# A graph network's first normalisation transposed once in 32 bits, and four recurrent rounds in the attention's drain

## The chip, the cores and the metric

The kernel runs on one core of one Trainium2 chip. The metric is device time in microseconds of one execution. A core has five engines that run their own instruction streams and wait for one another by semaphores: TensorE (PE, matmuls and transposes into PSUM), VectorE (DVE), ScalarE (ACT), GpSimd (POOL) and SyncE (SP), which here only issues DMAs. Each stream executes in its written order.

## The reference, cut to what matters

64 graphs of 128 nodes with 128 features go through four layers; after each the result is added to its input and normalised over the features. The first two layers are those that the change touches:

```python
def _L0_gnn_ref(h, adj, W, a):          # attention
    Wh = jnp.einsum('bnf,of->bno', h, W)
    e = (Wh @ a1)[:, :, None] + (Wh @ a2)[:, None, :]
    e = jnp.where(e > 0, e, ALPHA * e)
    e = jnp.where(adj == 0, NEG_INF, e)
    return jnp.einsum('bij,bjo->bio', jax.nn.softmax(e, axis=2), Wh)

def _L1_gnn_ref(x, adj, weight, w_ih, w_hh, b_ih, b_hh):   # three recurrent steps
    h = x
    for i in range(3):
        m = jnp.einsum('bnd,de->bne', h, weight[i])
        aggr = jnp.einsum('bst,bsd->btd', (adj != 0).astype(x.dtype), m)
        h = _gru_cell(aggr, h, w_ih, w_hh, b_ih, b_hh)
    return h

x = _layernorm(x + _L0_gnn_ref(x, adj, ...), axis=-1)
x = _layernorm(x + _L1_gnn_ref(x, adj, ...), axis=-1)
x = _layernorm(x + _L2_gnn_ref(x, adj, ...), axis=-1)   # attention again
x = _layernorm(x + _L3_gnn_ref(x, adj, ...), axis=-1)
```

The gates of the recurrent cell are r, z (sigmoid) and n = tanh(i_n + r * h_n); the new state is (1 - z) * n + z * h.

## The kernel before

**Tiling.** The 64 graphs form 16 groups (`NG`) of 4 (`GB`); a group's tile is 128 partitions by 512 columns (`GW`). Two groups, u = 0 and 1, form one of 8 pairs (`PAIRS`), and a pair is what one round of every stage takes. A tensor is node-major (nodes on partitions) or feature-major (features on partitions). To keep near 32-bit exactness with 16-bit matmuls, a value is held as a high and a low 16-bit half: `NP` holds the node-major halves, `TP` the feature-major halves, `HT` the feature-major value in 32 bits. `WK` is working space in 16 slots, `XS` and `Y` are names for some of its slots, `PS` is PSUM with 8 banks.

**First attention.** `attention(G0, ...)` gives each engine a function `round_(i, live)`: in round i pair i gets its scores (`live(0)`), pair i-1 its softmax, its product and its residual sum with statistics (`live(1)`), pair i-2 its normalisation (`live(2)`, VectorE's `ln_norm`, eight instructions at L879), and pair i-3 its way into the other layouts (`live(3)`). Rounds 0 to 3 are written out, 4 to 7 are a loop, and rounds 8 to 10, the drain, are written out again by `drained`, which takes a list of functions to call between them.

The way of the first normalisation into the other layouts, before: ScalarE copies the node-major result to `NP` high (`xh`, L598 like all of ScalarE's copies, behind the softmax of the same round), GpSimd forms `NP` low (`xl`, L1177), TensorE transposes both halves, 16 transposes of 128x128 in 16 bits a pair (L406), ScalarE copies both transposed halves to `TP` (`tev`, L598), and GpSimd adds them to `HT` (L1172). In GpSimd's `first_round` these stand ahead of `ln_rstd`, which VectorE's next normalisation needs (L1158, L1162). VectorE's `ln_norm` may overwrite the slots when GpSimd has read them (`xl`). SyncE stores the normalised x to `X` (L291), and `ln_norm` waits for that too.

**Recurrent stage.** `gru_round(j, ...)` for j = 0 to 25: pair j (of 24, three layers of eight) gets its message `q` (8 matmuls for each group, `PS<-A,NP`), pair j-1 its gates (18 matmuls of 512 columns for each group: `PS<-TP,HW` for the state, `PS<-WK,CW` for the message), pair j-2 its new state. For each of the two groups TensorE's order is q of pair j, then of pair j-1 the state part of n (`hn`, bank 6), r, the message part of n, and z. Before `hn` it waits for `t1` of the group before, which reads bank 6. VectorE's order for each group is: new state `h` of pair j-2 (L999, waits for GpSimd's `zd`), `ql`, the low half of the message of pair j (L1004), the low half `hl` of the new state (L1009), `t1` (L839) and `t2` (L1017) of pair j-1. GpSimd forms, for each group, the difference `d` (L1187) and the product `zd` (L1190). SyncE then brings the new state's halves to `NP` by DMA transposes (L257) for the layers after the first.

In the drain, round 0 stands behind the attention's round 8 and round 1 behind round 9; round 2 follows round 10 in a loop. GpSimd's recurrent rounds all stand behind its round 10 of the attention.

Of the kernel before, what the change touches and what calls it, by code (L numbers as in the profile page):

```python
# [39 lines left out]
NP_READY = 8 * PAIRS  # L40
# [4 lines left out]
def graph_kernel(nc, x, adj, W0, a0, wl, w_ih, w_hh, b_ih, b_hh, W2, a2, k0, k1, k2, k3, bias3, out):  # L45
    with ExitStack() as ctx:
# [123 lines left out]
        G0 = sems("g0", "e wh pt pv small leaky gmx nmx exp ptev whev rden xh xl tev ht" + TAIL)  # L170
# [53 lines left out]
        def gru_pipelined(eng, body, norm_step):  # L224
# [11 lines left out]
            with eng.Fori(1, PAIRS // 2 + 1) as i:  # L236
                for h in range(2):
                    body(i * 2 + h, h, lambda k: True, kinds=True)
# [25 lines left out]
        def _(eng):  # L264
# [4 lines left out]
            for h in range(2):  # L269
                for u in range(2):  # L270
                    eng.sem_inc(s_np[h][u], NP_READY)
# [14 lines left out]
            for S in (G0, G2):  # L286
                with eng.Fori(0, PAIRS) as i:
                    for u in range(2):
                        g = i * 2 + u
                        eng.wait_ge(S["norm"], at(g))  # L290
                        eng.dma_start(X[:, g], b4(XS[0][u])).then_inc(S["xc"][0][u], 16)  # L291
                if S is G0:
                    state_transposes(eng)
                    with eng.Fori(0, PAIRS // 2) as i:
                        for h in range(2):
                            for u in range(2):
                                g = i * 4 + (2 * h + u)
                                eng.wait_ge(L1["norm"], at(g))
                                eng.dma_start(X[:, g], b4(second_new(h, u))).then_inc(L1["xc"][h][u], 16)
# [16 lines left out]
        def _(eng):  # L316
# [55 lines left out]
            def attention(S, G, masked, evacuated, first):  # L372
                lag = 3 if first else 4

                def round_(i, live):
# [19 lines left out]
                    if live(lag):  # L395
                        for u in range(2):
# [103 lines left out]
            pipelined(eng, PAIRS, 3, attention(G0, 0, Z0, "tev", True), (gru_0, gru_1))  # L500
# [761 lines left out]
```

## Time and profile before

| | us |
|---|---|
| median of 3 runs | 622.66 (622.06 to 623.17) |
| profiled execution, device time | 622.17 |
| its span, first to last instruction | 620.3 |
| TensorE busy | 470.9 (76%) |
| VectorE busy | 502.6 (81%) |
| ScalarE busy | 425.4 (69%) |
| GpSimd busy | 313.9 (51%) |

The page divides the span into 40 slices, from which the stages can be told; the rows further down come from views of shorter stretches. Rows of a timeline give start, length, engine, line, operation, output and inputs, how many instructions were merged, and in brackets how long the engine stood idle ahead of the row and what ended that. Matmul ends are modelled, so neighbouring rows of TensorE may overlap by a few tenths. The first attention runs from about 57 to 153, the recurrent stage without a break from 177 to about 316, then it drains into the third layer.

### The profile page before, as it was taken

The page shows a single profiled execution, that of the slowest core. Times are in us where ns is not written, and L with a number is a line of the kernel's source. Part 1 is how long each engine was busy: PE and PEld are TensorE (multiplying, and loading weights), DVE is VectorE, ACT ScalarE, POOL GpSimd, SP SyncE. Part 2 cuts the span into 40 slices and gives each one's busy share as a digit, 9 for nine tenths or more (in the row PEclk, how much of TensorE's full clock was granted, in tenths as well). Part 3 has the DMA queues.
Part 4 walks back from the last instruction along what each step waited for, and adds up shares of the span by engine and source line. Part 5 has one row for each costly group of instructions (what it writes and reads, how often), then busy time and mean ns, then how long its engine had stood idle before and what let it go on. Part 6 is the DMA issues. An engine that isn't in the chain of part 4 may idle for free.

```text
span 620.3 us, 12834 instructions
## 1 busy us (share of the span) xinstructions
PE 470.9 (76%) x3339; PEld 320.1 (52%) x3339; DVE 502.6 (81%) x1199; ACT 425.4 (69%) x988; POOL 313.9 (51%) x304
## 2 busy tenths in 40 slices
PE   2667899966799999999998778734887874547762
PEld 1455687755345555555454444322666763447752
DVE  0697699998578888888899999883478889898882
ACT  2475788795478887767664878676596778436774
POOL 1121055655466656566666655651036544646672
PEclk9756898996899999999999999965898989669885
DMA  6490001010013232323210001002000011011223
GB/s 158 125 288 24 1 36 69 35 68 34 35 35 69 51 68 51 69 51 66 52 34 1 35 35 51 35 34 85 3 2 36 35 46 56 34 52 51 68 85 88
DMA packets 69643, 34.88 MB, mean 56 GB/s; under 512 B 37344, under 2 KB 63456, under 8 KB 69600
## 3 DMA queue, kind: packets, MB, share of 16 engines
q1 hardware_dynamic: 66048, 33.56, 19.9%
q10 hardware_dynamic: 3552, 0.79, 0.6%
q8 instruction: 20, 0.33, 0.2%
q14 instruction: 23, 0.19, 0.1%
HBM read 9.18 MB, written 4.19 MB: 22 GB/s over the span
## 4 chain that ended last, share of the span: by engine, by line
DVE 34%; PE 31%; issue 9%; ACT 8%; POOL 6%; DVEq 1%; ACTq 0%; POOLq 0%
PE PS L318 30%; DVE WK L879 7%; DVE WK L839 5%; DVE stats L849 4%; POOL ipow L1158 3%; DVE HT L999 2%; DVE stats L1033 2%; ACT TP L598 2%; DVE gmx L942 2%; ACT WK L782 2%; DVE HT L1029 2%; DVE NP L1031 2%; DVE TP L1041 1%; ACT WK L672 1%; ACT WK L598 1%
## 5 line engine op out<-in xcount | busy, mean ns | idle before, releaser
L318 PE MATMUL PS<-TP,HW 128*128 (+1 forms) x432 | 111.3, 385 | 11.0 <-DVE WK L839 9.6
L1158 POOL TENSOR_TENSOR ipow<-pvar,half 128x8 f32<-128x8 f32 x32 | 55.5, 1734 | 120.9 <-DVE pvar L839 120.9
L318 PE MATMUL PS<-WK,CW 128*128 128x512 f16 x432 | 110.1, 382 | 0.0
L1187 POOL TENSOR_TENSOR WK<-HT,WK 128x512 f32<-128x512 f32 x48 | 61.1, 1272 | 59.2 <-ACT WK L712 57.3
L598 ACT ACTIVATE WK<-PS 128x512 f32<-128x512 f32 (+1 forms) x144 | 78.0, 596 | 16.0 <-PE PS L318 16.0
L1190 POOL TENSOR_TENSOR WK<-WK 128x512 f32<-128x512 f32 x48 | 74.9, 1560 | 3.8
L1009 DVE TENSOR_TENSOR TP<-HT,TP (+1 forms) x48 | 57.3, 1194 | 20.1 <-ACT TP L598 19.0
L318 PEld LDWEIGHTS PS<-WK,CW 128*128 128x128 f16 (+1 forms) x432 | 42.6, 99 | 52.0 <-issue 1.9
L328 PE MATMUL PS<-idf,WK 128*128 128x128 f32 x192 | 39.4, 349 | 39.2 <-DVE TP L1041 27.8
L318 PEld LDWEIGHTS PS<-TP,HW 128*128 128x128 f16 x432 | 41.0, 99 | 52.6 <-issue 9.1
L879 DVE TENSOR_SCALAR WK<-WK,mean,rstd 128x128 f32<-128x128 f32 x128 | 58.5, 526 | 4.9 <-POOL rstd L1162 2.9
L672 ACT ACTIVATE WK<-WK,nmx 128x128 f32<-128x128 f32 x128 | 49.4, 388 | 17.0 <-DVE nmx L948 17.0
L318 PE MATMUL PS<-WK 128*128 128x128 f32 x256 | 41.4, 328 | 20.4 <-ACT WK L598 20.4
L733 ACT ACTIVATE WK<-PS,brz 128x512 f32<-128x512 f32 x48 | 32.8, 683 | 32.7 <-PE PS L318 32.7
L328 PEld LDWEIGHTS PS<-idf,WK 128*128 128x128 f32 x192 | 27.9, 179 | 48.1 <-issue 40.4
L318 PEld LDWEIGHTS PS<-WK 128*128 128x128 f32 x256 | 38.1, 236 | 22.8 <-ACT WK L598 22.8
L598 ACT ACTIVATE TP<-HT (+1 forms) x48 | 30.1, 628 | 28.5 <-DVE HT L999 27.6
L999 DVE TENSOR_TENSOR HT<-WK 128x512 f32 (+1 forms) x48 | 37.4, 779 | 6.8 <-POOL WK L1190 6.8
L849 DVE BATCH_NORM_STATS2 stats<-WK 128x6 f32<-128x128 f32 x192 | 39.2, 274 | 0.0
L598 ACT ACTIVATE TP<-PS 128x512 f16<-128x512 f32 (+3 forms) x48 | 33.7, 735 | 6.0 <-PE PS L328 5.7
L839 DVE SCALAR_TENSOR_TENSOR WK<-PS,bhn,WK 128x512 f32<-128x512 f32 x48 | 35.5, 739 | 1.7 <-ACT WK L721 1.7
L782 ACT ACTIVATE WK<-WK,shift,rstd 128x128 f32<-128x128 f32 x64 | 25.5, 481 | 16.5 <-POOL shift L1165 16.5
(116 smaller groups left out, 1079.4 us busy)
## 6 DMA issues: line engine op xcount, KB each, us to landing
X<-WK SPq DMA_DIRECT2D x48, 256.0 KB, 2.3
WK<-in_adj_dram SPq DMA_DIRECT2D x16, 256.0 KB, 4.3
X<-in_x_dram SPq DMA_DIRECT2D x16, 256.0 KB, 4.5
out_dram<-WK SPq DMA_DIRECT2D x16, 256.0 KB, 2.3
NP<-TP SPq DMA_TRANSPOSE x32, 3.0
NP<-in_L_gnn_w_ih_dram ACTq DMA_DIRECT2D x1, 192.0 KB, 2.6
NP<-in_L_gnn_w_hh_dram ACTq DMA_DIRECT2D x1, 192.0 KB, 2.7
NP<-in_L_gnn_weight_dram ACTq DMA_DIRECT2D x1, 192.0 KB, 2.9
```

What stands on the lines that cost most here:

```text
L318: return eng.matmul(o, lhsT, rhs, start=start, stop=stop, skip_group_check=True)
L328: last = eng.transpose(PS[:, bank, cols(b)], slot[:, cols(b)], idf[:])
L598: return eng.activation(o, i, ACT.Copy, scale=scale)
L672: last = eng.activation(WK[:, 6 + u, cols(b)], WK[:, 4 + u, cols(b)], ACT.Exp, bias=nmx[:, k:k + 1], scale=1.0 / WS, accum_out=den[:, k:k ...
L839: return eng.scalar_tensor_tensor(out=o, in0=a, scalar=s, in1=b, op0=op0, op1=op1)
L849: last = eng.bn_stats(stats[:, h, u * GB + b, :], ln_slots(S, h)[1][u][:, cols(b)])
L879: last = eng.tensor_scalar(XS[0][u][:, cols(b)], Y[0][u][:, cols(b)], mean[:, 0, k:k + 1], rstd[:, 0, k:k + 1], ALU.subtract, ALU.mult)
L999: tt(HT[:, g, :], WK[:, 6 + u, :], WK[:, 10 + u, :], ALU.add).then_inc(GR["h"], 1)
L1009: tt(TP[:, g, 1, :], HT[:, g, :], TP[:, g, 0, :], ALU.subtract).then_inc(GR["hl"], 1)
L1158: tt(ipow[:, h, :], pvar[:, h, :], half[:], ALU.pow).then_inc(S["pw"], 1)
L1187: tt(WK[:, 10 + u, :], HT[:, g, :], WK[:, 6 + u, :], ALU.subtract).then_inc(GR["d"], 1)
L1190: tt(WK[:, 10 + u, :], WK[:, 10 + u, :], WK[:, 4 + u, :], ALU.mult).then_inc(GR["zd"], 1)
```

## The change

**The first normalisation's layouts.** TensorE now transposes the node-major 32-bit result itself (`x_transpose`, 8 transposes of 128x128 a pair). ScalarE copies the transposed tile twice, in 32 bits to `HT` and in 16 bits to `TP` high (`tev`); GpSimd subtracts to get `TP` low (`tl`, in the place of the addition to `HT`). The node-major halves come from `TP` by a DMA transpose on SyncE's queue, the one that the later layers use, now called for all 48 (`state_transpose`); for the first 16 they are issued between the stores of x, four groups behind. `xh` and `xl` are gone, and `ln_norm` now waits for TensorE's transposes of the pair before.

**The first recurrent rounds.** Rounds 0 and 1 stand behind the attention's round 8, round 2 behind round 9, round 3 behind round 10, and the loop begins with round 4. GpSimd does its recurrent round 0 between the attention's rounds 9 and 10. ScalarE's `Square` of rounds 2 to 9, which counts edge kinds, writes the slot of z and not a slot that the attention still uses, and z waits for it.

```diff
-            return [lambda j=j: body(j, j, lambda k: k <= j) for j in range(2)]
+            return [lambda j=j: body(j, j % 2, lambda k: k <= j, kinds=j >= 2) for j in range(4)]
...
+        def state_transpose(eng, k):
+            h, u, g = k // 2 % 2, k % 2, k % NG
+            if k >= 4:
+                eng.wait_ge(s_np[h][u], k // 4 * 16)
+            if k < NG:
+                eng.wait_ge(G0["tl"], at(g))
+            else:
+                eng.wait_ge(GR["hl"], at(k - NG) + NG)
+            eng.dma_start_transpose(NP[:, g].rearrange("p s (b n) -> p (s b) n", b=GB),
+                                    TP[:, g].rearrange("p s n -> p (s n)")).then_inc(s_np[h][u], 16)
...
+            for g in range(NG + 4):
+                if g < NG:
+                    eng.wait_ge(G0["norm"], at(g))
+                    eng.dma_start(X[:, g], b4(XS[0][g % 2])).then_inc(G0["xc"][0][g % 2], 16)
+                if g >= 4:
+                    state_transpose(eng, g - 4)
+            for k in range(NG, LAYERS * NG):
+                state_transpose(eng, k)
...
-                            if first:
-                                eng.wait_ge(S["xl"], at(g))
-                                bank = PS[:, 2 + u, :].bitcast(F16)
-                                for s in range(2):
-                                    for b in range(GB):
-                                        last = eng.transpose(bank[:, s * GW + b * P:s * GW + (b + 1) * P],
-                                                             NP[:, g, s, cols(b)], idh[:])
-                            else:
-                                eng.wait_ge(S["norm"], at(g))
-                                last = x_transpose(XS[0][u], 2 + u)
-                            last.then_inc(S["tr"], 1)
+                            eng.wait_ge(S["norm"], at(g))
+                            x_transpose(XS[0][u], 2 + u).then_inc(S["tr"], 1)
...
-            def gru_1():
-                eng.wait_ge(G0["y"], ALL)
-                eng.wait_ge(G0["tev"], at(3))
-                gru_first(gru_round)[1]()
-            def gru_0():
-                eng.wait_ge(G0["leaky"], ALL)
-                gru_first(gru_round)[0]()
+            def gru_0_1():
+                eng.wait_ge(G0["leaky"], ALL)
+                first_rounds[0]()
+                eng.wait_ge(G0["y"], ALL)
+                eng.wait_ge(G0["tl"], at(1))
+                first_rounds[1]()
+            def gru_2():
+                eng.wait_ge(G0["tl"], at(3))
+                first_rounds[2]()
-            pipelined(eng, PAIRS, 3, attention(G0, 0, Z0, "tev", True), (gru_0, gru_1))
-            eng.wait_ge(G0["tev"], ALL)
+            pipelined(eng, PAIRS, 3, attention(G0, 0, Z0, "tev", True), (gru_0_1, gru_2))
+            eng.wait_ge(G0["tl"], at(5))
+            first_rounds[3]()
+            eng.wait_ge(G0["tl"], ALL)
...
-                            copy(TP[:, g].rearrange("p s n -> p (s n)"), PS[:, 2 + u, :].bitcast(F16)).then_inc(S["tev"], 1)
+                            copy(HT[:, g, :], PS[:, 2 + u, :])
+                            copy(TP[:, g, 0, :], PS[:, 2 + u, :]).then_inc(S["tev"], 1)
-                            copy(NP[:, g, 0, :], XS[0][u]).then_inc(S["xh"], 1)
-                        eng.activation(Y[0][u], CT[:, g, :], ACT.Square, bias=mhalf[:, 0:1],
+                        eng.wait_ge(GR["zd"], at((j - 1) * 2 + u, 2))
+                        eng.activation(WK[:, 4 + u, :], CT[:, g, :], ACT.Square, bias=mhalf[:, 0:1],
+                        if kinds:
+                            eng.wait_ge(GR["kq"], at((j - 2) * 2 + u))
...
-                            eng.wait_ge(S["xl"], at((i - 2) * 2 + 1, 2))
+                            eng.wait_ge(S["tr"], at((i - 2) * 2 + 1, 2))
                             ln_norm(S, i - 2)
...
-                        tt(HT[:, g, :], TP[:, g, 0, :], TP[:, g, 1, :], ALU.add).then_inc(G0["ht"], 1)
-                        tt(NP[:, g, 1, :], XS[0][u], NP[:, g, 0, :], ALU.subtract).then_inc(G0["xl"], 1)
+                        tt(TP[:, g, 1, :], HT[:, g, :], TP[:, g, 0, :], ALU.subtract).then_inc(G0["tl"], 1)
-            pipelined(eng, PAIRS, 3, first_round)
-            with eng.Fori(0, LAST_ROUND - 1) as j:
+            pipelined(eng, PAIRS, 3, first_round, (lambda: None, lambda: gru_round(0)))
+            with eng.Fori(1, LAST_ROUND - 1) as j:
                 gru_round(j)
```

The pieces follow the file: SyncE, TensorE's attention, TensorE's drain, ScalarE, VectorE, GpSimd. ScalarE and VectorE get their rounds 0 to 3 in the same places as TensorE.

What stands in a row on TensorE in the drain, before, from the transposes of pair 6 (`PS<-idh,NP`) over recurrent round 1 (`PS<-A,NP` is a message, `TP,HW` and `WK,CW` are gates, twice) to the transposes of pair 7:

```order
L406 MATMUL PS<-idh,NP 128x128 x16
L318 MATMUL PS<-A,NP 128x128 x8
L318 MATMUL PS<-TP,HW 128x512 x6
L318 MATMUL PS<-WK,CW 128x512 x6
L318 MATMUL PS<-TP,HW 128x512 x3
L318 MATMUL PS<-WK,CW 128x512 x3
L318 MATMUL PS<-A,NP 128x128 x8
L318 MATMUL PS<-TP,HW 128x512 x6
L318 MATMUL PS<-WK,CW 128x512 x6
L318 MATMUL PS<-TP,HW 128x512 x3
L318 MATMUL PS<-WK,CW 128x512 x3
L406 MATMUL PS<-idh,NP 128x128 x16
```

And now, again from the transposes of pair 6 (`PS<-idf,WK`, in 32 bits) to those of pair 7:

```order
L333 MATMUL PS<-idf,WK 128x128 x8
L323 MATMUL PS<-A,NP 128x128 x8
L323 MATMUL PS<-TP,HW 128x512 x6
L323 MATMUL PS<-WK,CW 128x512 x6
L323 MATMUL PS<-TP,HW 128x512 x3
L323 MATMUL PS<-WK,CW 128x512 x3
L323 MATMUL PS<-A,NP 128x128 x8
L323 MATMUL PS<-TP,HW 128x512 x6
L323 MATMUL PS<-WK,CW 128x512 x6
L323 MATMUL PS<-TP,HW 128x512 x3
L323 MATMUL PS<-WK,CW 128x512 x3
L333 MATMUL PS<-idf,WK 128x128 x8
```

The rows between the two transposes are round 1 before and round 2 now; round 1 has moved ahead of the transposes of pair 6.

On GpSimd, before, from the addition of pair 5 (`HT<-TP`) to the end of its attention rounds (`ipow` and `rstd` are pair 7's):

```order
L1172 TENSOR_TENSOR HT<-TP 128x512 x2
L1177 TENSOR_TENSOR NP<-WK,NP 128x512 x2
L1158 TENSOR_TENSOR ipow<-pvar,half 128x8
L1162 TENSOR_TENSOR rstd<-ipow,rootp 128x8
L1172 TENSOR_TENSOR HT<-TP 128x512 x2
L1177 TENSOR_TENSOR NP<-WK,NP 128x512 x2
L1172 TENSOR_TENSOR HT<-TP 128x512 x2
L1193 UNCONDITIONAL_BRANCH
```

And now, from the subtraction of pair 5 (`TP<-HT,TP`), with the recurrent differences (`WK<-HT,WK`) and products (`WK<-WK`) of pair 0:

```order
L1184 TENSOR_TENSOR TP<-HT,TP 128x512 x2
L1170 TENSOR_TENSOR ipow<-pvar,half 128x8
L1174 TENSOR_TENSOR rstd<-ipow,rootp 128x8
L1184 TENSOR_TENSOR TP<-HT,TP 128x512 x2
L1194 TENSOR_TENSOR WK<-HT,WK 128x512
L1197 TENSOR_TENSOR WK<-WK 128x512
L1194 TENSOR_TENSOR WK<-HT,WK 128x512
L1197 TENSOR_TENSOR WK<-WK 128x512
L1184 TENSOR_TENSOR TP<-HT,TP 128x512 x2
L1200 UNCONDITIONAL_BRANCH
```

The recurrent round of pair 0 has moved ahead of the last attention work of GpSimd, that of pair 7; the loop behind the branch begins with pair 1.

## Rows read from the trace of the kernel before

**Rows 1.** Busy us (and instructions) of PE, PEld, DVE, ACT, POOL; granted clock; DMA

```profile
144.50:169.30 24.80, 15.78 (x103) 8.88 (x100) 17.93 (x45) 12.77 (x18) 11.21 (x11) 0.78 0.12 43
177.02:185.87 8.85, 8.83 (x52) 4.51 (x53) 7.74 (x11) 7.26 (x15) 5.50 (x4) 1.00 0.32 61
185.87:315.70 129.83, 128.58 (x755) 65.95 (x756) 114.22 (x146) 97.55 (x172) 83.14 (x59) 1.00 0.31 59
```

**Rows 2.** Timeline of VectorE, one round of the first attention (start, us)

```profile
109.15 1.29 DVE L938 TENSOR_TENSOR WK<-PS,WK 128x512 f32<-128x512 f32 x2
...
111.66 0.60 DVE L948 TENSOR_SCALAR nmx<-gmx 128x8 f32<-128x8 f32 x1
112.17 3.04 DVE L879 TENSOR_SCALAR WK<-WK,mean,rstd 128x128 f32<-128x128 f32 x8
...
120.19 1.29 DVE L938 TENSOR_TENSOR WK<-PS,WK 128x512 f32<-128x512 f32 x2 [0.49 <-issue]
```

**Rows 3.** Timeline of VectorE in round 2 of the first attention

```profile
80.73 0.17 DVE L948 TENSOR_SCALAR nmx<-gmx 128x8 f32<-128x8 f32 x1
80.85 2.14 DVE L879 TENSOR_SCALAR WK<-WK,mean,rstd 128x128 f32<-128x128 f32 x8
```

**Rows 4.** Timeline of GpSimd in the round of rows 2

```profile
109.19 1.65 POOL L1158 TENSOR_TENSOR ipow<-pvar,half 128x8 f32<-128x8 f32 x1 [1.16 <-DVE pvar L839]
...
111.08 2.27 POOL L1172 TENSOR_TENSOR HT<-TP  x2
```

**Rows 5.** Timeline of TensorE: transposes of the first attention, and of the third layer's

```profile
108.36 1.11 PE L406 MATMUL PS<-idh,NP 128*128 128x128 f16 x8 [0.19 <-issue]
...
472.98 1.04 PE L328 MATMUL PS<-idf,WK 128*128 128x128 f32 x8
```

**Rows 6.** Timeline of TensorE in the drain and recurrent rounds 1 and 2

```profile
153.29 1.01 PE L318 MATMUL PS<-A,NP 128*128 128x128 f16 x8 [2.17 <-DVE WK L1004]
154.10 2.77 PE L318 MATMUL PS<-TP,HW 128*128 128x512 f16 x6
156.66 2.62 PE L318 MATMUL PS<-WK,CW 128*128 128x512 f16 x6
...
162.03 1.46 PE L318 MATMUL PS<-TP,HW 128*128 128x512 f16 x6 [1.02 <-DVE WK L839]
...
165.91 1.06 PE L406 MATMUL PS<-idh,NP 128*128 128x128 f16 x16
169.28 1.37 PE L318 MATMUL PS<-A,NP 128*128 x8 [2.31 <-ACT TP L598]
170.69 2.42 PE L318 MATMUL PS<-TP,HW 128*128 x6
...
177.02 1.47 PE L318 MATMUL PS<-TP,HW 128*128 x6 [0.88 <-DVE WK L839]
```

**Rows 7.** Timeline of GpSimd in the drain

```profile
167.79 2.25 POOL L1172 TENSOR_TENSOR HT<-TP 128x512 f32<-128x512 f16 x2 [6.54 <-ACT TP L598]
170.01 1.26 POOL L1187 TENSOR_TENSOR WK<-HT,WK 128x512 f32<-128x512 f32 x1
171.35 1.27 POOL L1190 TENSOR_TENSOR WK<-WK 128x512 f32<-128x512 f32 x1
```

**Rows 8.** Timeline of VectorE in recurrent round 2, first group: h and t1

```profile
172.76 1.64 DVE L999 TENSOR_TENSOR HT<-WK 128x512 f32 x1 [6.39 <-POOL WK L1190]
...
176.01 0.74 DVE L839 SCALAR_TENSOR_TENSOR WK<-PS,bhn,WK 128x512 f32<-128x512 f32 x1
```

**Rows 9.** VectorE's L879 in 141 to 149, ns minimum/median/maximum, first and last start

```profile
L879 DVE TENSOR_SCALAR WK<-WK,mean,rstd x8: 331/333/1303, 143.4 to 146.8; 128x128 f32<-128x128 f32 x8
```

**Rows 10.** TensorE by microsecond: length, busy (instructions), granted clock, DMA

```profile
168.00:169.00 1.00, 0.00 (x0) 1.00 0.00 0
...
170.00:171.00 1.00, 0.96 (x6) 0.50 0.00 0
```

**Rows 11.** The page's DMA issues, KB each, us to landing

```profile
X<-WK SPq DMA_DIRECT2D x48, 256.0 KB, 2.3
...
NP<-TP SPq DMA_TRANSPOSE x32, 3.0
```

More of the change, by code:

```diff
@@ L169, in graph_kernel @@
         I = sems("in", "a1 z0 z2 cat kt kev xs tr xth xtl")
-        G0 = sems("g0", "e wh pt pv small leaky gmx nmx exp ptev whev rden xh xl tev ht" + TAIL)
+        G0 = sems("g0", "e wh pt pv small leaky gmx nmx exp ptev whev rden tev tl" + TAIL)
         GR = sems("gr", "kq q rg zg hn gi r z qh ql hh hl t1 t2 n d zd h")
@@ L234, in with_norm @@
                 norm_step(p, p % 2, 1 - u, lambda k: 0 <= p - k < PAIRS)
-            with eng.Fori(1, PAIRS // 2 + 1) as i:
+            with eng.Fori(2, PAIRS // 2 + 1) as i:
                 for h in range(2):
@@ L285, in _ @@
                         eng.dma_start(X[:, g], xg[g]).then_inc(s_x[h][u], 16)
-            for S in (G0, G2):
-                with eng.Fori(0, PAIRS) as i:
-                    for u in range(2):
-                        g = i * 2 + u
-                        eng.wait_ge(S["norm"], at(g))
[L291 to L299, printed above, removed]
+            for g in range(NG + 4):
[6 more added lines that the diff above has]
+                state_transpose(eng, k)
+            with eng.Fori(0, PAIRS // 2) as i:
+                for h in range(2):
+                    for u in range(2):
+                        g = i * 4 + (2 * h + u)
+                        eng.wait_ge(L1["norm"], at(g))
+                        eng.dma_start(X[:, g], b4(second_new(h, u))).then_inc(L1["xc"][h][u], 16)
+            with eng.Fori(0, PAIRS) as i:
+                for u in range(2):
+                    g = i * 2 + u
+                    eng.wait_ge(G2["norm"], at(g))
+                    eng.dma_start(X[:, g], b4(XS[0][u])).then_inc(G2["xc"][0][u], 16)
             with eng.Fori(0, PAIRS // 2) as i:
@@ L589, in _ @@
             credit(eng, I, "cat xth z0")
[L590 removed]
+            credit(eng, G0, "small exp ptev whev tev")
             credit(eng, GR, "r z qh hh n kq")
@@ L674, in round_ @@
                             last.then_inc(S["exp"], 1)
-                    if first and live(2):
-                        for u in range(2):
-                            g = (i - 2) * 2 + u
-                            eng.wait_ge(S["norm"], at(g))
-                            copy(NP[:, g, 0, :], XS[0][u]).then_inc(S["xh"], 1)
                     if first and live(0):
@@ L765, in norm_step, with gru_0_1 @@
                     hi_part()
-            def gru_0():
+            first_rounds = gru_first(gru_round)
+            def gru_0_1():
                 eng.preload_act_table(ACT.Sigmoid)
-                gru_first(gru_round)[0]()
-            pipelined(eng, PAIRS, 3, attention(G0, True), (gru_0, gru_first(gru_round)[1]))
+                first_rounds[0]()
+                first_rounds[1]()
+            pipelined(eng, PAIRS, 3, attention(G0, True), (gru_0_1, first_rounds[2]))
+            first_rounds[3]()
             gru_pipelined(eng, gru_round, norm_step)
@@ L1043, in _, with gru_0_1 @@
             eng.wait_ge(I["tr"], ALL)
-            pipelined(eng, PAIRS, 3, attention(G0, True), gru_first(gru_round))
+            first_rounds = gru_first(gru_round)
+            def gru_0_1():
+                first_rounds[0]()
+                first_rounds[1]()
+            pipelined(eng, PAIRS, 3, attention(G0, True), (gru_0_1, first_rounds[2]))
+            first_rounds[3]()
             gru_pipelined(eng, gru_round, norm_step)
@@ L1140, in _ @@
             credit(eng, I, "xs")
-            credit(eng, G0, "pw rstd xl ht")
+            credit(eng, G0, "pw rstd tl")
             credit(eng, GR, "d zd")
@@ L1171, in first_round @@
                         eng.wait_ge(G0["tev"], at(g))
-                        tt(HT[:, g, :], TP[:, g, 0, :], TP[:, g, 1, :], ALU.add).then_inc(G0["ht"], 1)
-                if live(2):
-                    for u in range(2):
-                        g = (i - 2) * 2 + u
-                        eng.wait_ge(G0["xh"], at(g))
-                        tt(NP[:, g, 1, :], XS[0][u], NP[:, g, 0, :], ALU.subtract).then_inc(G0["xl"], 1)
+                        tt(TP[:, g, 1, :], HT[:, g, :], TP[:, g, 0, :], ALU.subtract).then_inc(G0["tl"], 1)
                 if live(1):
```

14 lines of the change are left out of this document (1 added, 13 removed).

## Prediction

> **What bounds the kernel now.** I read the stages first (busy time by stretch), then one round of the first attention on VectorE and GpSimd, then the stretch where the attention drains into the recurrent stage, engine by engine.
>
> The recurrent stage is bound by TensorE. From 185.87 to 315.70 it works 128.58 of 129.83 us, and one round (two graph groups, 52 matmuls) takes 8.85 us [rows 1]. So what enters that stage late is not made up: whenever the first unbroken round starts later, the end is later by as much.
>
> The first attention is bound by VectorE. One round there, from the maximum of pair 5 to that of pair 6, takes 120.19 - 109.15 = 11.04 us [rows 2], and nearly all of it is VectorE's own chain. GpSimd costs VectorE time too: nmx takes 0.60 us and the eight normalising instructions 3.04 us while GpSimd forms HT (111.08 to 113.35) [rows 2, 4], against 0.17 and 2.14 us in an early round without that work [rows 3]. That is 1.3 us a round.
>
> Between the two stages nothing is full: in 144.50 to 169.30 TensorE works 15.78 of 24.80 us at a mean granted clock of 0.78 [rows 1].
>
> **The chain that sets the start of the recurrent stage.** Before, TensorE's transposes of pair 7 start at 165.91; then come ScalarE's copies; GpSimd's HT from 167.79; GpSimd's difference and product for pair 0 (170.01 and 171.35); VectorE's new state h at 172.76, held by GpSimd until 174.40; then ql, the low half, and t1 at 176.01; and this releases TensorE at 177.02 [rows 6, 7, 8]. From first transpose to release: 177.02 - 165.91 = 11.1 us. The important point is that GpSimd and VectorE execute in order: h waits for the product, the product stands behind the attention's work, and t1, which TensorE waits for (it frees bank 6), stands behind h.
>
> **The change part by part.**
>
> *Steady attention rounds.* TensorE loses 16 transposes of 16 bits a pair (two groups of 8 at 1.11 us) and gains 8 of 32 bits; the third layer's attention has the same eight in 1.04 us [rows 5]. So -1.2 us a round on an engine that isn't the bound. ScalarE loses two copies and splits the evacuation in two, GpSimd loses one of its two big additions: also off the path. The new low-half subtraction stands where HT stood, behind rstd, so VectorE still loses its 1.3 us. The new wait of VectorE's normalisation for the transposes (before: for GpSimd) holds back everything behind it on VectorE (residual sums, statistics), but TensorE's transposes of the pair before end some 5 us ahead of it (109.47 against 112.17 in the round shown, before the 2.2 us become 1.0 and before the copy of 1 us ahead of them on ScalarE goes) [rows 2, 5]. I take 0 for these rounds; bounds -1 and +2 us over all of them.
>
> *SyncE's queue.* Each store of x now has a 16-bit DMA transpose behind it: 3.0 us to landing against 2.3 for a store [rows 11]. So a store that stands behind one lands at most 5.3 us after it could be issued, and its slot is rewritten a round (10.5 us) later: some 5 us of cover. Without it VectorE's normalisation would wait for the store. 0, and a rival below.
>
> *Drain, up to round 1.* GpSimd's 16-bit halves are gone. One of the eight normalising instructions for pair 6 took 1.30 us instead of 0.33 for one of them [rows 9]: -1.0 us on VectorE, and TensorE's round 1 waits for VectorE there (it starts at 153.29) [rows 6]. In round 1 TensorE waits 1.02 us at 162.03 for t1, which was late because ScalarE stood in the copy of pair 7 first [rows 6]. That copy is gone, and the normalisation of pair 7 now stands behind the round: -1.0. So the transposes of pair 6, which now come right behind round 1, start at 165.91 - 2.0 = 163.9.
>
> *Round 2.* The order has the same chain with pair 6 in place of pair 7: transposes, ScalarE's copies (two of 512 for each group instead of one of 1024), GpSimd's subtraction, difference and product of pair 0, h, t1. The normalisation of pair 7 stands on VectorE meanwhile, one instruction passing at the end of each GpSimd instruction, and is through at about +7 us, when the product is ready. So release at 163.9 + 11.1 = 175.0, 2.0 us earlier than before. TensorE's own work up to there (1.0 transposes, half a round 4.4, messages 0.5) ends at 169.9: it stands 5.1 us.
>
> *Round 3, the added piece.* Before, this place was already running unbroken. Now the transposes of pair 7 stand behind round 2 on TensorE, the subtraction of pair 7 stands on GpSimd ahead of the difference and product of pair 1, and h of pair 1 stands on VectorE ahead of the t1 that TensorE needs in round 3. The chain is paid a second time: 11.1 us from the transposes, in which TensorE has 1.0 + 4.4 + 0.5 = 6.0 us to do. It stands 5.1 us more.
>
> *Clock.* A wait of 2.3 us ahead of 169.28 brought the granted clock to 0.50 (1.2 GHz) [rows 6, 10]; matmuls then ran at half speed to 173.11 (2.42 us for six instead of 1.47), and from 153.29 to 159.28 (2.77 and 2.62) [rows 6]. Half of these stretches is lost: 1.9 and 3.0 us. I take 2.4 for each of the two new waits of 5.1 us, 0 as the lower bound since after 1.02 and 0.88 us of idle time six matmuls took 1.46 and 1.47 [rows 6].
>
> *The sum.* Release in round 2 at 175.0; gates of that half 3.9 + 2.4 give the transposes of pair 7 at 181.3; +11.1 is the release in round 3 at 192.4; +3.9 + 2.4 gives the end of round 3 at 198.7. Before, the end of round 3 is 177.02 + 8.85 + 3.9 = 189.8. From there on both run the same TensorE-bound rounds, so +8.9 us, on the profiled 622.17 us (span 620.3 and 1.9 around it; the median 622.66 is 0.5 above): **631.0 us.** Bounds: without any clock loss and with h not held by GpSimd in either chain (1.0 each, 1.64 against 0.68), 189.8 becomes 191.9, so 624.3; with 3.0 us at both waits and h one GpSimd instruction later (1.3), 201.2, so 633.6.
>
> **Rivals.**
>
> *A, the clock holds.* Two waits, but the granted clock stays up: 8.9 - 4.8 = +4.1, 626.3 us. Against it: rows 6 and 10. The Trainium skill's page "TensorE: Matmul & The Clock Gate", section "HAM oscillation", says that a kernel whose waits are long enough pays the slow clock anew behind each of them, at half of the throttled time; by that rule both waits cost, and this rival falls.
>
> *B, the second wait doesn't stand (the other side).* If the chain behind pair 7 is hidden under TensorE's own 6.0 us, only the 2.0 us gained and the 1.0 us of transposes remain: 621.2 us, or 623.6 with one clock drop. It decides at a chain of 6.0 us from transposes to release. Against it: GpSimd's part alone (two subtractions 2.26, difference 1.27, product 1.27) is 4.8, ScalarE's copies ahead of it 1.9, VectorE's work from h to the end of t1 4.0, or 3.0 if h isn't held [rows 7, 8].
>
> *C, GpSimd leaves VectorE's way.* If the new subtraction landed behind the normalisation, 1.3 us for each of rounds 3 to 7 come back: -6.5, 624.5 us. It needs the copies to end over 1.2 us later than rstd; they get earlier. The Trainium skill's page "SBUF — State Buffer", section "SBUF: two separate sides", makes the shared port an exclusive lock for the whole instruction, whoever starts first: by it the new subtraction holds VectorE as HT did, unless it moves in time. The 1.30 us of rows 9 agree.
>
> *D, stores late.* A transpose ahead of a store on SyncE's queue holds back the next normalisation. Each us is paid in six rounds: with 1 us, 637 us. The cover of some 5 us speaks against it.
>
> **How the numbers follow.** Forecast 0.64, A 0.14, B 0.10, C 0.05, D 0.07. Forecast, A and part of C fill 624.5 to 633.8; outside lie B, D and some of C's spread. About 0.2%, 1.2 us, is what a measurement can tell from no change. Faster by that (B without a clock drop): 0.06; within it (the rest of B, some of C): 0.08; slower: 0.86.
>
> **What would show it.** In the trace of the changed kernel: attention rounds still 10.5 to 11 us on VectorE; TensorE idle about 5 us twice between 165 and 195, each ended by VectorE's t1, with GpSimd's subtraction of pair 6 and of pair 7 just ahead of the difference; granted clock 0.5 behind each; 8.85 us a round from then on. Wrong if the second wait is under 2 us, if the attention rounds change by over 0.5 us each, or if recurrent rounds past the fourth still wait.

## The result and the profile after

The changed kernel takes 629.08 us in the median of 4 runs (627.01 to 630.45), the kernel before 622.36 (4 runs, 620.97 to 623.17). The ratio is 1.0099 with a 95% interval of 1.0077 to 1.0121: **slower by 6.7 us**, 1.9 us less than the forecast of 631.0 and inside its range. The profiled execution took 629.74 us with a span of 628.0 us, against 622.17 and 620.3 before, so the two traces differ by 7.6 us in device time and 7.7 in span, a little more than the medians.

Where it went can be read from TensorE in the drain. This is its timeline in the changed kernel, cut to the rows that answer [rows 6] (start, length, engine, line, operation, in brackets the idle time ahead of the row and what ended it):

```profile
152.50 1.01 PE L323 MATMUL PS<-A,NP 128*128 128x128 f16 x8 [9.36 <-DVE WK L1009]
...
163.95 1.04 PE L333 MATMUL PS<-idf,WK 128*128 128x128 f32 x8
...
175.09 2.72 PE L323 MATMUL PS<-TP,HW 128*128 128x512 f16 x6 [5.32 <-DVE WK L844]
...
180.74 1.04 PE L333 MATMUL PS<-idf,WK 128*128 128x128 f32 x8
...
191.76 2.72 PE L323 MATMUL PS<-TP,HW 128*128 128x512 f16 x6 [5.21 <-DVE WK L844]
...
197.61 0.61 PE L323 MATMUL PS<-A,NP 128*128 x8
```

Round 1 starts at 152.50, 0.8 us earlier than in [rows 6]; the 9.36 us ahead of it are no new loss, since the transposes of pair 6, which stood there, now stand behind the round. Then TensorE stands 5.32 and 5.21 us, each time until VectorE's `t1` (L844) frees bank 6, and each time 11.1 or 11.0 us after it transposed a pair (163.95 to 175.09, 180.74 to 191.76). Round 3 ends at 197.61; before it ended at 177.02 + 8.85 + 3.9 = 189.8.

The same stretch as windows, first of the changed kernel, then of the kernel before (length, busy us and instructions of PE, PEld, DVE, ACT and POOL, granted clock, DMA share, GB/s), each from the start of round 1 to the end of round 3:

```profile
152.50:197.61 45.11, 34.58 (x173) 16.87 (x174) 27.05 (x35) 22.43 (x42) 19.29 (x16) 0.79 0.34 69
```

```profile
153.29:189.80 36.51, 32.24 (x173) 16.06 (x174) 24.30 (x34) 21.57 (x38) 21.14 (x18) 0.88 0.16 37
```

It grew by 45.11 - 36.51 = 8.6 us. TensorE's idle time went from 4.27 to 10.53 us (+6.26), and its busy time from 32.24 to 34.58 (+2.34) for as many instructions, since the mean granted clock fell from 0.88 to 0.79. Less the 0.8 us of the earlier start, this is +7.8 us, and the spans differ by 7.7. So in these two traces nothing is left for the other stages to explain. The recurrent rounds behind it ran as before, 119.48 of 120.24 us busy at clock 1.00, as in [rows 1]; here are a window of them, and a row of the chain of work that ended last, in which a round stands as 8.84 us of TensorE:

```profile
202.76:323.00 120.24, 119.48 (x702) 61.35 (x702) 105.97 (x136) 89.69 (x158) 77.14 (x55) 1.00 0.32 59
```

```profile
202.76 8.84 PE PS L323 x52
```

What made the waits long stands on GpSimd and VectorE. GpSimd's timeline:

```profile
165.89 2.38 POOL L1184 TENSOR_TENSOR TP<-HT,TP 128x512 f16<-128x512 f32 x2 [12.14 <-ACT TP L600]
168.24 1.26 POOL L1194 TENSOR_TENSOR WK<-HT,WK 128x512 f32<-128x512 f32 x1
169.58 1.26 POOL L1197 TENSOR_TENSOR WK<-WK 128x512 f32<-128x512 f32 x1
...
182.68 2.27 POOL L1184 TENSOR_TENSOR TP<-HT,TP 128x512 f16<-128x512 f32 x2 [8.94 <-ACT TP L600]
184.91 1.27 POOL L1194 TENSOR_TENSOR WK<-HT,WK 128x512 f32<-128x512 f32 x1
186.25 1.26 POOL L1197 TENSOR_TENSOR WK<-WK 128x512 f32<-128x512 f32 x1
```

VectorE's timeline at the same two places:

```profile
165.03 5.89 DVE L884 TENSOR_SCALAR WK<-WK,mean,rstd 128x128 f32<-128x128 f32 x8 [0.62 <-PE PS L333]
170.87 1.73 DVE L1004 TENSOR_TENSOR HT<-WK 128x512 f32<-128x512 f32 x1
...
174.21 0.74 DVE L844 SCALAR_TENSOR_TENSOR WK<-PS,bhn,WK 128x512 f32<-128x512 f32 x1
...
187.55 1.74 DVE L1004 TENSOR_TENSOR HT<-WK 128x512 f32<-128x512 f32 x1 [6.35 <-POOL WK L1197]
...
190.88 0.74 DVE L844 SCALAR_TENSOR_TENSOR WK<-PS,bhn,WK 128x512 f32<-128x512 f32 x1
```

Read both together: the subtraction (L1184) waits for ScalarE's copy of the transposed pair; difference (L1194) and product (L1197) stand behind it; VectorE's `h` (L1004) follows the product, and `t1` (L844) stands 3.3 us further down on VectorE. That is the chain of [rows 7, 8], paid twice. In the first of the two, VectorE's own queue holds `h` just as long: the normalisation of pair 7 (L884) ends at 170.92, the product at 170.84.

The attention's rounds didn't move: GpSimd's subtraction starts at 111.11 with `rstd` just ahead of it, as the addition did in [rows 4], and VectorE's round is still 120.23 - 109.03 = 11.2 us (11.04 before) with 0.76 and 3.05 us where [rows 2] have 0.60 and 3.04:

```profile
109.03 1.29 DVE L943 TENSOR_TENSOR WK<-PS,WK 128x512 f32<-128x512 f32 x2
...
111.54 0.76 DVE L953 TENSOR_SCALAR nmx<-gmx 128x8 f32<-128x8 f32 x1
112.21 3.05 DVE L884 TENSOR_SCALAR WK<-WK,mean,rstd 128x128 f32<-128x128 f32 x8
...
120.23 1.29 DVE L943 TENSOR_TENSOR WK<-PS,WK 128x512 f32<-128x512 f32 x2 [0.49 <-issue]
```

### The profile page after: what moved, and what is told of

Read it like the earlier page. It is cut to its first block, busy times and chain, and to the rows that moved or that the text cites. A ratio compares the mean times of both kernels' runs of the same rounds, so it can differ in the third digit from the quotient of the medians.

```text
span 628.0 us, 12490 instructions
## 1 busy us (share of the span) xinstructions
PE 465.1 (74%) x3275; PEld 312.3 (50%) x3275; DVE 502.0 (80%) x1199; ACT 417.6 (67%) x988; POOL 295.5 (47%) x288
## 4 chain that ended last, share of the span: by engine, by line
DVE 34%; PE 31%; issue 8%; ACT 8%; POOL 5%; DVEq 1%; ACTq 0%; POOLq 0%
PE PS L323 30%; DVE WK L884 7%; DVE WK L844 5%; DVE stats L854 4%; POOL ipow L1170 3%; DVE HT L1004 2%; ACT TP L600 2%; DVE stats L1038 2%; DVE gmx L947 2%; ACT WK L787 2%; ACT WK L600 2%; DVE HT L1034 1%; DVE NP L1036 1%; DVE TP L1046 1%; ACT WK L675 1%
## 5 line engine op out<-in xcount | busy, mean ns | idle before, releaser
L323 PE MATMUL PS<-TP,HW 128*128 (+1 forms) x432 | 112.8, 389 | 18.7 <-DVE WK L844 17.5
L323 PE MATMUL PS<-WK,CW 128*128 128x512 f16 x432 | 112.6, 389 | 0.0
L1194 POOL TENSOR_TENSOR WK<-HT,WK 128x512 f32<-128x512 f32 x48 | 61.1, 1274 | 57.6 <-ACT WK L710 55.7
L333 PE MATMUL PS<-idf,WK 128*128 128x128 f32 x256 | 51.1, 347 | 39.6 <-DVE TP L1046 27.1
L1197 POOL TENSOR_TENSOR WK<-WK 128x512 f32<-128x512 f32 x48 | 74.5, 1551 | 3.8
L333 PEld LDWEIGHTS PS<-idf,WK 128*128 128x128 f32 x256 | 37.4, 179 | 49.9 <-issue 41.0
L884 DVE TENSOR_SCALAR WK<-WK,mean,rstd 128x128 f32<-128x128 f32 x128 | 57.6, 519 | 4.7 <-POOL rstd L1174 2.9
L734 ACT ACTIVATE WK<-PS,brz 128x512 f32<-128x512 f32 x48 | 32.8, 684 | 33.6 <-PE PS L323 33.4
L323 PE MATMUL PS<-WK 128*128 128x128 f32 x256 | 38.0, 310 | 22.9 <-ACT WK L600 22.9
L323 PEld LDWEIGHTS PS<-WK 128*128 128x128 f32 x256 | 34.9, 218 | 26.3 <-ACT WK L600 26.3
L1004 DVE TENSOR_TENSOR HT<-WK 128x512 f32 (+1 forms) x48 | 38.5, 802 | 6.7 <-POOL WK L1197 6.7
L844 DVE SCALAR_TENSOR_TENSOR WK<-PS,bhn,WK 128x512 f32<-128x512 f32 x48 | 35.5, 740 | 7.8 <-ACT WK L719 7.8
L719 ACT ACTIVATE WK<-PS,brz 128x512 f32<-128x512 f32 x48 | 32.7, 682 | 11.8 <-PE PS L323 10.2
L323 PE MATMUL PS<-A,NP 128*128 (+1 forms) x384 | 29.5, 221 | 9.4 <-DVE WK L1009 9.4
```

Of the source, the lines that this page charges most:

```text
L323: return eng.matmul(o, lhsT, rhs, start=start, stop=stop, skip_group_check=True)
L333: last = eng.transpose(PS[:, bank, cols(b)], slot[:, cols(b)], idf[:])
L844: return eng.scalar_tensor_tensor(out=o, in0=a, scalar=s, in1=b, op0=op0, op1=op1)
L884: last = eng.tensor_scalar(XS[0][u][:, cols(b)], Y[0][u][:, cols(b)], mean[:, 0, k:k + 1], rstd[:, 0, k:k + 1], ALU.subtract, ALU.mult)
L1004: tt(HT[:, g, :], WK[:, 6 + u, :], WK[:, 10 + u, :], ALU.add).then_inc(GR["h"], 1)
L1194: tt(WK[:, 10 + u, :], HT[:, g, :], WK[:, 6 + u, :], ALU.subtract).then_inc(GR["d"], 1)
```

## The experiments

**The theory:** the time is lost to the chain (transposes, copies, GpSimd's subtraction, difference and product, `h`, `t1`) that stands a second time ahead of a round, and to TensorE's clock behind the two waits. **The rivals:** the new layouts themselves cost it (32-bit transposes, DMA transposes in the stores' queue), or GpSimd's place beside VectorE, or TensorE's idle time alone without the clock. The diffs are against the changed kernel, that of e2 against the kernel before. Each kernel is compared with the kernel before on its own chip (medians 623.19 us for e1 to e4, 623.49 for e5 to e7). Since the kernel before differs by up to 1.1 us between these sets of runs (622.36 for the change), a difference to the change's 629.08 is good to about 1 us only.

| kernel | median us | ratio to before | 95% interval |
|---|---|---|---|
| the change | 629.08 | 1.0099 | 1.0077 to 1.0121 |
| e1, layouts alone | 620.39 | 0.9936 | 0.9911 to 0.9961 |
| e2, order alone | 633.45 | 1.0148 | 1.0102 to 1.0193 |
| e3, pair 7's subtraction behind round 1 | 624.7 | 1.0009 | 0.9984 to 1.0034 |
| e4, round 1 back, 2 and 3 behind the attention | 615.79 | 0.9863 | 0.9818 to 0.9907 |
| e5, both waits filled with matmuls | 625.4 | 1.0041 | 1.0022 to 1.006 |
| e6, subtraction behind the normalisation | 622.73 | 0.9985 | 0.9968 to 1.0001 |
| e7, e4 and e6 together | 607.07 | 0.9744 | 0.9712 to 0.9777 |

### e1: the new layouts with the old places of the rounds

```diff
-            return [lambda j=j: body(j, j % 2, lambda k: k <= j, kinds=j >= 2) for j in range(4)]
+            return [lambda j=j: body(j, j % 2, lambda k: k <= j, kinds=j >= 2) for j in range(2)]
...
-            pipelined(eng, PAIRS, 3, attention(G0, 0, Z0, "tev", True), (gru_0_1, gru_2))
-            eng.wait_ge(G0["tl"], at(5))
-            first_rounds[3]()
+            pipelined(eng, PAIRS, 3, attention(G0, 0, Z0, "tev", True), (gru_0, gru_1))
```

(GpSimd's recurrent rounds go back behind its round 10 in the same way.)

> The new layouts (32-bit transposes, HT and TP from one tile, node-major halves by DMA) with the old places of the recurrent rounds: 0 behind round 8, 1 behind round 9, the rest behind round 10, GpSimd's all behind round 10. Chain theory (the loss is GpSimd's in-order work, paid twice): the chain from the transposes of pair 7 to the release is paid once and starts some 2 us earlier than before, so about 620.4 us, 2 us under before. Layout theory (the 32-bit transposes or the 16 more DMA transposes cost the time): most of the 6.7 us stays, 626 to 629 us.

Measured: 620.39 us, faster than before. So the layouts aren't what costs; alone they gain. The time came out as expected, but not all of the working did. TensorE's timeline around the single chain:

```profile
163.91 1.04 PE L333 MATMUL PS<-idf,WK 128*128 128x128 f32 x8
168.80 1.20 PE L323 MATMUL PS<-A,NP 128*128 x8 [3.85 <-POOL TP L1173]
...
176.07 1.46 PE L323 MATMUL PS<-TP,HW 128*128 x6
```

The transposes come at 163.91, 2.0 us earlier than in [rows 6]. But the matmuls that the expected release at about 175.0 (163.91 and a chain of 11.1) was to free start at 176.07 with no wait ahead of them. Before the loop TensorE waits for all of GpSimd's subtractions, to 168.80, and its own work from there is what ends last. VectorE's `h` wasn't held by GpSimd either, as the rows of VectorE and of GpSimd show:

```profile
170.82 0.69 DVE L998 TENSOR_TENSOR HT<-WK 128x512 f32 x1 [6.46 <-POOL WK L1186]
```

```profile
171.61 1.27 POOL L1183 TENSOR_TENSOR WK<-HT,WK 128x512 f32<-128x512 f32 x1 [0.93 <-DVE HT L998]
```

GpSimd had nothing to run at that moment. The bracket names `h`, but in the kernel this difference waits for the new-state gate `n` of its own group, and ScalarE's tanh for it (L706) runs from 170.61 to 171.32, behind its copy (170.12) of the message that TensorE had started only at 168.80. On the trace 1.0 us is gained at this place (176.07 against 177.02), and the profiled executions differ by 1.1 (621.05 against 622.17); the medians differ by 2.8. What of that belongs to the layouts beyond 1.0 us isn't settled.

### e2: the new places of the rounds with the old layouts

```diff
-            pipelined(eng, PAIRS, 3, attention(G0, 0, Z0, "tev", True), (gru_0, gru_1))
+            pipelined(eng, PAIRS, 3, attention(G0, 0, Z0, "tev", True), (gru_0_1, gru_2))
+            eng.wait_ge(G0["tev"], at(5))
+            first_rounds[3]()
             eng.wait_ge(G0["tev"], ALL)
```

(together with the four first rounds, and GpSimd's, VectorE's and ScalarE's edits for them)

> The old layouts with the new places of the rounds (0 and 1 behind round 8, 2 behind 9, 3 behind 10, GpSimd's round 0 between 9 and 10). Chain theory: two waits of TensorE in rounds 2 and 3, the first longer than in the changed kernel since GpSimd also has the low half of pair 7 ahead of the difference: 631 to 635 us. Layout theory: the order alone costs nothing, 620 to 623 us.

Measured: 633.45 us, more than the whole change. The order alone costs some 10 us, of which the layouts give a part back. TensorE's two waits in this kernel:

```profile
178.13 2.72 PE L318 MATMUL PS<-TP,HW 128*128 128x512 f16 x6 [7.49 <-DVE WK L853]
...
194.66 2.72 PE L318 MATMUL PS<-TP,HW 128*128 128x512 f16 x6 [5.12 <-DVE WK L853]
```

The first is 2.2 us longer than with the new layouts. GpSimd's timeline tells why: its work ahead of the difference (L1208) has the low halves `xl` in it (L1198), which the new layouts don't need.

```profile
166.68 2.42 POOL L1193 TENSOR_TENSOR HT<-TP 128x512 f32<-128x512 f16 x2 [10.73 <-ACT TP L605]
169.06 2.27 POOL L1198 TENSOR_TENSOR NP<-WK,NP 128x512 f16<-128x512 f32 x2
171.29 1.26 POOL L1208 TENSOR_TENSOR WK<-HT,WK 128x512 f32<-128x512 f32 x1
```

### e3: the second chain taken apart on GpSimd

```diff
-            pipelined(eng, PAIRS, 3, first_round, (lambda: None, lambda: gru_round(0)))
-            with eng.Fori(1, LAST_ROUND - 1) as j:
+            filled(eng, PAIRS, 3, first_round)
+            first_round(PAIRS, lambda k: k >= 1)
+            first_round(PAIRS + 1, lambda k: k >= 2)
+            gru_round(0)
+            gru_round(1)
+            first_round(PAIRS + 2, lambda k: k >= 3)
+            with eng.Fori(2, LAST_ROUND - 1) as j:
```

Only GpSimd's order changes: the subtraction of pair 7 stands behind its recurrent round 1, so the difference and product of pair 1 no longer wait for the transposes of pair 7.

> The changed kernel with one move on GpSimd: the last subtraction (pair 7) stands behind recurrent round 1 instead of ahead of it; TensorE, VectorE and ScalarE as in the changed kernel. Chain theory: the wait in round 3 falls from 5.2 to about 1 us and the clock stays up behind it, 622 to 625 us. If that wait came from elsewhere (transposes on TensorE, ScalarE's copies), it stays over 4 us and the time at 628 to 630 us.

Measured: 624.7 us, 4.4 below the change. TensorE's two waits now:

```profile
175.10 2.72 PE L323 MATMUL PS<-TP,HW 128*128 128x512 f16 x6 [5.32 <-DVE WK L844]
...
181.75 1.04 PE L333 MATMUL PS<-idf,WK 128*128 128x128 f32 x8
...
188.39 1.46 PE L323 MATMUL PS<-TP,HW 128*128 128x512 f16 x6 [0.82 <-DVE WK L844]
```

The first wait is untouched at 5.32 us, the second falls from 5.21 to 0.82, and the six matmuls behind it run at full speed (1.46 us, not 2.72). So 4.4 of the 5.2 us of the second wait came from the place of the subtraction in GpSimd's order. Behind the first wait the clock costs more than in the change, although the wait is the same: from the release to the next transposes (175.10 to 181.75) it takes 6.65 us and not 5.65.

### e4: both chains taken apart

```diff
-            pipelined(eng, PAIRS, 3, attention(G0, 0, Z0, "tev", True), (gru_0_1, gru_2))
+            pipelined(eng, PAIRS, 3, attention(G0, 0, Z0, "tev", True), (gru_0, gru_1))
+            eng.wait_ge(G0["tl"], at(3))
+            first_rounds[2]()
             eng.wait_ge(G0["tl"], at(5))
             first_rounds[3]()
```

Round 1 goes back behind the attention's round 9, rounds 2 and 3 stand behind round 10, on TensorE, ScalarE and VectorE; GpSimd keeps the order of the change. So the transposes of pair 6 come ahead of round 1, and those of pair 7 ahead of round 2, while GpSimd does pair 0 before it needs them.

> The changed kernel with round 1 moved back behind round 9 and rounds 2 and 3 behind round 10, while GpSimd keeps recurrent round 0 ahead of the subtraction of pair 7: so neither h of pair 0 nor h of pair 1 stands behind transposes that TensorE has just made. Chain theory: the release in round 2 comes at about 170 to 171 instead of 175, with no second wait, 614 to 618 us. If ScalarE's copies or the matmuls of round 1 set the release, it stays at 175 and the time at 620 us.

Measured: 615.79 us, 13.3 below the change and 1.4% below the kernel before. TensorE's two waits, and then GpSimd's subtraction of pair 7 behind the difference and product of round 0 (the last of them at 169.73):

```profile
171.01 1.46 PE L323 MATMUL PS<-TP,HW 128*128 128x512 f16 x6 [0.82 <-DVE WK L844]
...
180.26 1.46 PE L323 MATMUL PS<-TP,HW 128*128 128x512 f16 x6 [0.40 <-DVE WK L844]
```

```profile
171.29 2.73 POOL L1181 TENSOR_TENSOR TP<-HT,TP 128x512 f16<-128x512 f32 x2
```

The window from the start of round 1 to the end of round 3, to be set beside the two windows of the result:

```profile
153.86:184.15 30.29, 29.07 (x165) 14.92 (x166) 23.31 (x34) 20.46 (x38) 19.91 (x16) 0.94 0.47 96
```

It lasts 30.29 us instead of 45.11, with 1.22 us of idle time on TensorE instead of 10.53; about 1 us of the difference is that the transposes of pair 6 now stand ahead of the window. The layouts and the early rounds are worth having; the order in which the change puts them is what loses.

### e5: the waits filled, the chain left alone

```diff
+                        if u and isinstance(j, int) and j in (2, 3):
+                            eng.wait_ge(G0["tev"], at(2 * j + 8))
+                            for _ in range(20):
+                                mm(PS[:, 2, :], idh[:], A1[:, 0, :])
```

Twenty matmuls whose result nobody reads stand in each of the two waits; the chain to `t1` is as in the change.

> The changed kernel, and TensorE does 20 needless matmuls of 512 columns (0.216 us each, 4.3 us) into a free PSUM bank inside each of its two waits of 5.2 and 5.3 us, ahead of the wait for t1. Clock theory: the two waits keep their place and end, but the granted clock stays at 1.00 behind them, so the six and twelve slow matmuls run at full speed: 1.8 and 1.9 us less, about 625.4 us. If the matmuls behind a wait are slow for another reason (weights, instruction fetch), the time stays at 628 to 630 us.

Measured: 625.4 us, 3.7 below the change. TensorE's timeline: the filler, and the matmuls behind the two waits (the second filler stands in the second wait in the same way):

```profile
169.96 4.48 PE L323 MATMUL PS<-A,idh 128*128 128x512 f16 x20
175.44 1.46 PE L323 MATMUL PS<-TP,HW 128*128 128x512 f16 x6 [1.01 <-DVE WK L848]
...
179.33 1.04 PE L333 MATMUL PS<-idf,WK 128*128 128x128 f32 x8
...
190.36 1.46 PE L323 MATMUL PS<-TP,HW 128*128 128x512 f16 x6 [0.90 <-DVE WK L848]
```

Each release still comes 11.1 and 11.0 us behind the transposes (164.31 to 175.44, 179.33 to 190.36), but the six matmuls take 1.46 us. TensorE in the microsecond from 176 to 177, first in the change, then with the filler (length, busy time and instructions of PE, granted clock, DMA share, GB/s):

```profile
176.00:177.00 1.00, 1.00 (x4) 0.50 0.92 168
```

```profile
176.00:177.00 1.00, 1.00 (x7) 1.00 1.10 211
```

The filler left the granted clock at 1.00 (2.4 GHz), where the change has 0.50 (1.2 GHz) behind a wait of 5.32 us. From release to the end of the half it now takes 3.9 us both times (175.44 to 179.33, 190.36 to 194.24), where the change takes 5.65 and 5.85. So of the change's loss about 3.7 us is the clock behind the two waits, and the rest is the waits.

### e6: GpSimd's subtraction out of VectorE's way

```diff
                 if live(3):
+                    if live(2):
+                        eng.wait_ge(G0["norm"], at((i - 2) * 2 + 1))
```

(in GpSimd's `first_round`, ahead of the subtraction of pair i-3: it waits until VectorE has normalised pair i-2)

> The changed kernel, with GpSimd's subtraction for pair i-3 waiting until VectorE has normalised pair i-2 in the same round. Port theory (a GpSimd instruction holds VectorE's normalising instructions and nmx, 1.3 us a round): attention rounds 3 to 7 take 9.3 instead of 10.7 us and the normalisation of pair 6 about 1.6 us less; the first chain in the drain gets some 1.3 us longer, since the subtraction of pair 6 then stands behind the normalisation of pair 7. Together about 622 us (620 to 624). If VectorE's normalisation is slow there for another reason, or the subtraction then holds the residual sums and statistics just as much, 628 to 631 us.

Measured: 622.73 us, 6.4 below the change. VectorE's round, to be set beside [rows 2] and the rows of the change above:

```profile
107.19 1.29 DVE L943 TENSOR_TENSOR WK<-PS,WK 128x512 f32<-128x512 f32 x2
...
109.69 0.17 DVE L953 TENSOR_SCALAR nmx<-gmx 128x8 f32<-128x8 f32 x1
109.88 2.14 DVE L884 TENSOR_SCALAR WK<-WK,mean,rstd 128x128 f32<-128x128 f32 x8
...
116.99 1.29 DVE L943 TENSOR_TENSOR WK<-PS,WK 128x512 f32<-128x512 f32 x2 [0.49 <-issue]
```

The round takes 9.8 us, and 0.17 and 2.14 us stand where GpSimd's work had made 0.76 and 3.05: the values of [rows 3]. GpSimd starts the subtraction when the normalisation is done:

```profile
112.39 2.28 POOL L1186 TENSOR_TENSOR TP<-HT,TP  x2 [3.24 <-DVE WK L884]
```

VectorE's residual sums and statistics, which now run beside it, take 2.15 and 1.63 us as in the change, so it didn't pay there. TensorE's two waits are still there (6.55 and 5.20 us), the first 1.2 us longer, because the subtraction ahead of it now waits for the normalisation of pair 7:

```profile
168.18 2.72 PE L323 MATMUL PS<-TP,HW 128*128 128x512 f16 x6 [6.55 <-DVE WK L844]
```

So this gain doesn't come from the chain, which got longer: round 1 starts at 145.23 instead of 152.50, and a part of that is lost again behind it.

### e7: e4 and e6 together

> Round 1 behind round 9, rounds 2 and 3 behind round 10 (as in the run before that splits the chain), and GpSimd's subtraction behind the normalisation. Both gains should add: 615.8 less 6.5 in the rounds and 1.6 in the drain, about 608 us (606 to 611). If another engine (ScalarE at some 8.9 us a round, TensorE) becomes the bound of the attention rounds, 611 to 614 us.

Measured: 607.07 us, **2.6% faster than the kernel before** (ratio 0.9744, 0.9712 to 0.9777) and faster than the changed kernel. TensorE's start of round 1 and its two waits:

```profile
144.81 1.01 PE L323 MATMUL PS<-A,NP 128*128 128x128 f16 x8 [4.44 <-DVE WK L1009]
...
162.05 1.46 PE L323 MATMUL PS<-TP,HW 128*128 128x512 f16 x6 [0.82 <-DVE WK L844]
...
171.30 1.46 PE L323 MATMUL PS<-TP,HW 128*128 128x512 f16 x6 [0.40 <-DVE WK L844]
```

Round 1 starts at 144.81, 9.05 us earlier than in e4, and the stretch from there to the end of round 3 is as short as in e4 (30.4 us). The medians of e4 and e7 differ by 8.7, so this second gain lies ahead of round 1, in the attention's rounds.

## Why the prediction was right, point by point

- **What bounds the kernel, and that lateness isn't made up:** right. Round 3 ends 7.8 us later, the spans differ by 7.7, and the rounds behind run at 8.8 us with TensorE busy throughout.
- **Steady attention rounds and SyncE's queue at 0:** right. A round is 11.2 us on VectorE where [rows 2] have 11.04, and from pair 3 to pair 7 the normalising steps keep their pace (`nmx` at 89.99 and 133.26, before at 90.10 and 133.23). A DMA transpose lands in 3.1 us instead of 3.0 [rows 11], and in the whole trace no wait of VectorE is ended by a store. e1 shows the layouts without the new order to be no loss.
- **Drain, up to round 1:** right. Round 1 starts at 152.50, the transposes of pair 6 at 163.95; 152.3 and 163.9 follow from the terms of the sum. That both agree to 0.2 us is luck in part. All engines run the same instructions up to here in e3 and e5, and there round 1 starts at 153.86 and 154.12, because the attention itself came later in these executions; the slow clock then lasted a shorter time in round 1, and the transposes come at 163.97 and 164.31.
- **Round 2:** right. Release at 175.09 (175.0), a wait of 5.32 us (5.1). The normalisation of pair 7 took 5.89 us on VectorE and was through at 170.92, the product at 170.84: it fitted by a hair, and `h` was held to 1.73 us.
- **Round 3, the added piece:** right. A chain of 11.0 us and a wait of 5.21 (5.1), and e3 takes 4.4 us off it by GpSimd's order alone.
- **Clock: the term that was mis-sized for this execution.** The sum took 2.4 us for each wait, a value between two earlier stretches. The two windows in which it fell, from the release to the next transposes and to the end of round 3 (columns as in the windows of the result):

```profile
175.09:180.74 5.65, 5.65 (x19) 2.20 (x19) 3.46 (x6) 3.26 (x7) 0.00 (x0) 0.68 0.33 62
```

```profile
191.76:197.61 5.85, 5.84 (x19) 2.22 (x20) 4.41 (x6) 3.27 (x7) 2.86 (x2) 0.66 0.44 84
```

  At full clock such a half takes 3.9 us; they took 5.65 and 5.85, so the clock cost 1.75 and 1.95 us, 1.1 less than the 4.8 of the sum. This is the difference between the +8.9 of the sum and the +7.8 of the trace. The lower of the two stretches that the prediction had, 1.9 us behind a wait of 2.31 us, was the nearer one here. But the price isn't fixed by the length of the wait: behind the same 5.32 us in e3 the half took 6.65 us, 2.75 lost, and behind the 6.55 and 5.20 us of e6 2.4 and 2.3 were lost (168.18 to 174.47, 185.49 to 191.66). So 2.4 was a fair middle, and what sets the price in one execution isn't settled here. e5 removes the term: its halves take 3.9 us, and its median is 3.7 us lower.
- **The rest of the miss:** of the 1.9 us between 631.0 and the median, 1.1 are the clock's term, and 0.7 lie between the profiled execution (629.74) and the median (629.08), since the sum was made against a profiled execution. The range is given twice, as 624.3 to 633.6 and as 624.5 to 633.8; the sum gives the first, and the measured time lies in both.
- **The rivals.** A (the clock holds) fell with the granted clock of 0.50, and its time, 626.3, is near what e5 gives when the clock is made to hold (625.4). B (the second wait doesn't stand) fell with the wait of 5.21 us. C (GpSimd leaves VectorE's way) didn't happen, and e6, which makes it happen, gains 6.4 us. That this is so near to its price of 6.5 is luck: round 1 starts 7.3 us earlier, since the normalisation of pair 6 got faster beside the rounds, and the first wait, which the price left alone, grows by 1.2 us. D (stores late) left no trace.

What the prediction didn't see is how little separates this loss from a gain. It took the order as given and asked what it costs; e4 has the same work with rounds 1 and 2 moved by one place each, and turns +1.0% into -1.4%.

## What to carry to other kernels

When later work is pulled into the drain of an earlier stage, look on every engine that executes in order at what stands directly ahead of each piece: in these runs an early round was free only where all its pieces, on all engines, stood ahead of the next long chain and not behind it. A filled pipeline needs its producer one round ahead of the consumer: here the transposes of a pair have to be issued a full round before the piece of GpSimd that stands behind their result. And a long wait on TensorE cost more than its length here, because the matmuls behind it ran at half speed for a while: 10.5 us in two waits brought 3.7 us on top, while waits of 0.4 to 0.8 us in e3 and e4 brought nothing.

## What was not expected of the hardware

**VectorE and GpSimd take turns, instruction by instruction.** With GpSimd's queue full, the eight normalising instructions of pair 7 took 5.89 us instead of 2.14 [rows 3]. Their lengths (minimum, median and maximum in ns, then first and last start):

```profile
L884 DVE TENSOR_SCALAR WK<-WK,mean,rstd x8: 340/764/1416, 165.0 to 169.5; 128x128 f32<-128x128 f32 x8
```

The first four ran before GpSimd started at 165.89, in 0.34 us each; the other four took 1.18 to 1.42 us, one beside each of GpSimd's next four instructions (1.16 to 1.27 us). So this run of short instructions of VectorE beside a full queue of GpSimd went at GpSimd's pace, one for one. The Trainium skill's page "SBUF — State Buffer", section "SBUF: two separate sides", says that the two engines share a port which, for some kinds of VectorE's instructions, whoever starts first holds for the whole instruction; the rows agree with it. e6 shows that the loss isn't a fixed tax: the same subtraction a little later, beside other instructions of VectorE, cost it nothing that the trace shows, and 6.4 us came back.

**Needless matmuls can pay.** Twenty matmuls of no use in each of TensorE's two waits (e5) made the changed kernel 3.7 us faster, since the real ones behind them then ran at 2.4 GHz and not at 1.2.
